# Twelve of sixteen images of a groupnorm-attention kernel moved from straight-line code into a hardware loop

## The diff under test

Image 0 stays as it is. Images 1 to 12 are now run by a hardware loop of six iterations, whose body holds two images, one for each half of the image buffer. Images 13, 14 and 15 stay written out. `run_image` gets an image number that is an expression of the loop register for the twelve, so `g = img * ROWS`, the base of every row, and every image number in an address or in a count that a wait compares with, are register expressions in them too. Each engine's program has this loop.

```diff
--- before.py
+++ after.py
@@ -215,7 +215,10 @@
                         step(g + ROWS + i // UNROLL * UNROLL, 0, i % UNROLL, par, ROWS + i)

             run_image(0, 0, True, False)
-            for img in range(1, IMAGES):
+            with eng.Fori(0, IMAGES // 2 - 2) as q:
+                for s in range(2):
+                    run_image(q * 2 + (1 + s), 1 - s, False, False)
+            for img in range(IMAGES - 3, IMAGES):
                 run_image(img, img % 2, False, img == IMAGES - 1)
```

## The program it belongs to

```python
def _gn(v, G=32, eps=1e-5):
    B_, H_, W_, C_ = v.shape
    g = v.reshape(B_, H_, W_, G, C_ // G)
    m = jnp.mean(g, axis=(1, 2, 4), keepdims=True)
    s = jnp.var(g, axis=(1, 2, 4), keepdims=True)
    return ((g - m) / jnp.sqrt(s + eps)).reshape(v.shape)

def _L0_conv_ref(x, W_qkv, b_qkv):          # H = 2 heads, c = 64
    scale = C ** 0.5
    qkv = jnp.einsum('bglc,dc->bgld', x, W_qkv) + b_qkv
    qkv = qkv.reshape(B, G, L, 3, H, c).transpose(3, 0, 1, 4, 2, 5)
    q, k, v = (qkv[0], qkv[1], qkv[2])
    score = jnp.einsum('bghlc,bghmc->bghlm', q, k) / scale
    score = jax.nn.softmax(score, axis=-1)
    out = jnp.einsum('bghlm,bghmc->bghlc', score, v)
    return out.transpose(0, 1, 3, 2, 4).reshape(B, G, L, C)

x = x + _L0_conv_ref(_gn(x), L0_conv_W_qkv, L0_conv_b_qkv)
```

## Baseline

| | |
|---|---|
| time before, median of 3 | 3926.89 us (3923.84 to 3927.83) |
| profiled execution: its time, its span | 3927.83 us, 3926.0 us |
| instructions | 146106 |
| TensorE busy | 3816.5 us (97%) |
| VectorE busy | 3766.5 us (96%) |
| ScalarE busy | 3062.5 us (78%) |
| GpSimd busy | 2453.1 us (62%) |
| DMA queues q8 and q14, kind "instruction" | 140 and 131 packets, 2.29 and 1.07 MB |
| chain that ended last, by engine | TensorE 46%, VectorE 34%, issue 13%, VectorE's queue 2%, DMA 1%, ScalarE 1% |

### Profiler output for the unedited kernel

One profiled execution on the slowest core, in us unless ns is written; L12 is line 12 of the kernel. 1 busy time (PEld: TensorE's weight loads), 2 busy tenths in 40 slices (PEclk: granted clock), 3 DMA queues, 4 the chain that ended last, 5 costly groups with the idle time before them and its releaser, 6 DMA issues.

```text
span 3926.0 us, 146106 instructions
## 1 busy us (share of the span) xinstructions
PE 3816.5 (97%) x44133; PEld 2959.7 (75%) x44133; DVE 3766.5 (96%) x7138; ACT 3062.5 (78%) x8193; POOL 2453.1 (62%) x3089
## 2 busy tenths in 40 slices
PE   3999999999999999999999999999999999999999
PEld 2777777777777777777777777777777777777777
DVE  6999999999999999999999999999999999999998
ACT  3777878787787887878778787787877878787786
POOL 1657566575665656666565665656657566576787
PEclk9999999999999999999999999999999999999999
DMA  8999999999999999999999999999999999998989
GB/s 196 209 204 216 211 205 214 204 216 211 207 212 207 212 213 209 211 207 215 211 205 212 206 215 205 210 212 206 213 206 213 212 207 213 205 207 177 176 180 177
DMA packets 2441871, 809.20 MB, mean 206 GB/s; under 512 B 2179072, under 2 KB 2441600, under 8 KB 2441600
## 3 DMA queue, kind: packets, MB, share of 16 engines
q1 hardware_dynamic: 2311040, 679.97, 89.4%
q10 hardware_dynamic: 130560, 125.86, 11.1%
HBM read 134.42 MB, written 134.22 MB: 68 GB/s over the span
## 4 chain that ended last, share of the span: by engine, by line
PE 46%; DVE 34%; issue 13%; DVEq 2%; DMA 1%; ACT 1%; POOL 0%; SPq 0%; ACTq 0%; POOLq 0%
PE s_bank L297 13%; PE qk_bank L275 13%; DVE p_lo L434 13%; DVE neg_max L427 10%; PE o_bank L313 9%; PE v_bank L285 6%; DVE bn L458 4%; PE xt_bank L267 3%; PE v_bank L282 1%; DVE rsum L446 1%; DVEq L458 1%; DVE v_lo L440 1%; DVE o_norm L453 1%; DMA pt_lo<-p_lo 1%; ACT prob L392 1%
## 5 line engine op out<-in xcount | busy, mean ns | idle before, releaser
L598 POOL TENSOR_SCALAR p_hi<-prob 128x1024 f16<-128x1024 f32 x1024 | 1107.6, 1082 | 1419.8 <-ACT prob L392 1061.8
L392 ACT ACTIVATE prob<-s_bank,neg_max 128x256 f32<-128x256 f32 x4096 | 1609.2, 485 | 217.1 <-POOL y_ring L614 95.9
L434 DVE SCALAR_TENSOR_TENSOR p_lo<-prob,p_hi 128x1024 f16<-128x1024 f32 x1024 | 1324.9, 1294 | 50.2 <-POOL p_hi L598 33.4
L427 DVE TENSOR_REDUCE neg_max<-s_bank 128x2 f32<-128x512 f32 x2048 | 1305.5, 677 | 13.0 <-PE s_bank L297 12.3
L373 ACT ACTIVATE qk<-qk_bank,b_in 128x256 f32<-128x256 f32 x2048 | 858.4, 470 | 571.5 <-PE qk_bank L275 566.0
L297 PE MATMUL s_bank<-qk 64*128 64x256 f32 x8192 | 1163.4, 402 | 1.4 <-ACT qk L373 1.1
L275 PE MATMUL qk_bank<-xc,w_norm 128*128 128x256 f32 x4096 | 1159.3, 405 | 0.0
L614 POOL TENSOR_TENSOR y_ring<-image,o_norm 128x256 f32<-128x256 f32 x1024 | 1028.6, 1005 | 4.4 <-DMA out_dram<-y_ring 3.0
L275 PEld LDWEIGHTS qk_bank<-xc,w_norm 128*128 128x128 f32 x4096 | 694.7, 189 | 392.6 <-issue 331.7
L313 PE MATMUL o_bank<-v_hi,pt_lo 128*128 128x65 f16 x8192 | 850.8, 193 | 42.6 <-issue 19.7
L297 PEld LDWEIGHTS s_bank<-qk 64*128 64x128 f32 x8192 | 706.4, 186 | 219.9 <-issue 171.9
(11 more groups left out here) (72 smaller groups left out, 2104.9 us busy)
## 6 DMA issues: line engine op xcount, KB each, us to landing
out_dram<-y_ring SPq DMA_DIRECT2D x512, 256.0 KB, 2.8
image<-in_x_dram ACTq DMA_DIRECT2D x480, 256.0 KB, 3.5
pt_hi<-p_hi SPq DMA_TRANSPOSE x1024, 3.8
pt_lo<-p_lo SPq DMA_TRANSPOSE x1024, 3.3
image<-in_x_dram SPq DMA_DIRECT2D x4, 2048.0 KB, 16.3
w_in<-in_L_conv_W_qkv_dram SPq DMA_DIRECT2D x1, 192.0 KB, 2.5
b_in<-in_L_conv_b_qkv_dram SPq DMA_DIRECT2D x3, 0.5 KB, 2.1
```

The lines of the kernel that those rows point to most:

```text
L392: ins = act.activation(prob[:, m, c:c + TOK], s_bank[m][h][:, a * TOK:(a + 1) * TOK], ACT.Exp, bias=neg_max[:, m, h, a:a + 1])
L427: dve.tensor_reduce(neg_max[:, m, h, :], s_bank[m][h][:, :].rearrange("p (a k) -> p a k", a=J), AX.X, ALU.max, negate=True).then_inc(max_d ...
L434: dve.scalar_tensor_tensor(out=p_lo[:, v % 2, :], in0=prob[:, v % 2, :], scalar=P_SCALE, in1=p_hi[:, v % 2, :], op0=ALU.mult, op1=ALU.subt ...
L598: pool.tensor_scalar(p_hi[:, v % 2, :], prob[:, v % 2, :], P_SCALE, 1.0, ALU.mult, ALU.mult).then_inc(phi_done, 1)
```

## Timing with the edit

Change in run time: +1.3%.

The changed kernel took 3974.32 us (median of 4, 3972.85 to 3979.83) against 3925.36 us for the kernel before: a ratio of 1.013, 95% interval 1.0117 to 1.0141, so 49 us slower.

The account below looks back on a forecast made before the run. The prediction took TensorE to bound most of an image and VectorE the statistics rows. It summed 3926.9 + 14 (register work) + 9 (jumps back) = 3950 us, with a range from 3920 to 4025 us.

Parts of the forecast that it names:

- Step 1: At the loop's jumps back over two images' code: six jumps, each stalling an estimated 1.5 us, 9 us in all.
- Step 2: In the 12 statistics rows, VectorE's short dependent operations can't hide register work: 144 rows at 0.1 us, 14 us.
- Step 3: In the 48 looped rows per image, the added register term costs nothing: TensorE's queue is full, the issuing queue waits anyway.
- the feared 0.1 us in each of 576 rows: Upper-end case: the added register term also costs 0.1 us in each looped row, taking the time to about 4007 us.
- Step 4: In images 1 to 12, TensorE paces most of an image, VectorE the rows carrying the next image's statistics.

## Review

### Why the direction was right and the size was wrong

**The cause.** The kernel became 49 us slower because the new loop jumps back five times over the code of two images, and each jump costs about 9.2 us at the seam between two images: 5 x 9.2 = 46 us. At the jump the code of the pass's beginning is no longer at hand. TensorE's branch took 4.3 to 4.6 us instead of the 0.22 us of its near jumps, the four other engines got their next instruction 3 to 5 us late, and fetches of code appear in those gaps. The code was fetched anew in every pass: the program holds the code of only 6 images instead of 16, and yet q8 moved 153 packets of code instead of 140. (q8 carries TensorE's code: it moved 153 packets with the loop in TensorE's program alone, and 140 with it in the four others.) With three passes of four images, so only two jumps back and the same register work, the kernel was 22.6 us slower instead of 49: the two seams with a jump took 54.5 and 54.7 us, and the others 43.6 to 44.6 us, as before.

**How the 9.2 us are made up.** In one seam TensorE stood for 4.20 us, then, five matmuls later, for 1.64 us while the next block of code came, and of the roughly 9.5 us from its restart until the clock rose again it worked 7.9 us at 1.2 GHz instead of 2.4, which loses (9.5 - 1.64) / 2 = 3.9 us. Sum: 9.8 us. The matmuls show the same: from the first score matmul after the branch to that of the next row passed 9.3 us instead of 3.66, which is the second halt and 4.0 us for the clock. The seam itself was longer by 8.7 us (53.5 against 44.8), so about 1 us is made good in the rows that follow. The clock took nearly as much as the first halt. No run kept the halt and spared the clock, so this split is read from one kernel's trace. In the kernel before, the granted clock was at 1.00 all the way from 103 to 3915 us.

**Step 1, the price of a jump, failed in size.** This is the term of the sum that was mis-sized most. The prediction took 1.5 us for each of six jumps, 9 us in all. Six passes make five jumps back, and each cost 9.2 us, 46 us in all. The 1.5 us was an estimate with no row behind it. The trace before held only near jumps, over four rows, and these are free there (TensorE's branch 0.22 us, hidden behind matmuls), so that it could not price a far one; and it was left out that a halt of TensorE for several us would also cost its clock.

The Trainium skill says, on the page "Runtime: NRT & Kernel Launch", section "Instruction fetch mechanics", that code comes in blocks of 16 KiB, fetched ahead in sequence, and that a taken branch to a target outside what the engine holds has to wait for a fetch by DMA. The trace agrees: 16 KB packets (140 packets, 2.29 MB on q8 before), and halts of 4.20 and 1.64 us with a fetch in each. The section names a window of two blocks, and beside it an instruction memory of 128 KiB for TensorE. When sixteen rows instead of four were unrolled in a loop of TensorE's program, the jump back over these 94 KB of code took at most 0.22 us in each of 16 images, which goes against a window of two blocks of 16 KiB and agrees with the larger size. Over 283 KB it halted, which agrees with both.

**Step 2, register work in the statistics rows, failed.** The prediction charged 0.1 us for each of 144 rows in which VectorE computes the next image's statistics, 14 us, because VectorE's short dependent operations couldn't hide the waits and addresses that now stand in registers. In the seams without a jump, which hold the last eight rows of an image and the first four of the next, the changed kernel needed 44.0 us on average over images 1, 3, 5, 7, 9 and 11, and the kernel before 44.7 us: no cost. The other four statistics rows took 198.6 us in sum over images 1 to 12, against 197.3 us.

The rows on which the charge leaned had been read wrong as well. On the SyncE queue 0.06 us passed between a transpose and the following store in written-out rows and 0.20 us in looped ones, and the difference, 0.14 us, was taken as the price of a wait and an address in registers. But the store's own record is shorter by as much: 0.57 us in the written-out row and 0.43 us in the looped one. In the changed kernel, in a written-out row whose base is now in a register, the queue shows (start and duration):

```profile
1256.29 1.23 SPq L235 DMA_TRANSPOSE pt_lo<-p_lo  x1
1257.72 0.43 SPq L242 DMA_DIRECT2D out_dram<-y_ring  x1
```

From the end of the transpose to the end of the store it is 0.63 us in all three. Only the way to the next transpose became longer, by 0.06 us in the median of such rows (0.19 to 0.25 us).

**Step 3, the looped rows cost nothing, held nearly.** The 32 looped rows in which VectorE measures the next image took, over images 1 to 12, 1452.7 us in sum against 1447.7 us: 5 us over 384 rows, 0.013 us per row. With the loop in TensorE's program alone it was 1448.6 us, and with the loop in the four others alone 1453.7 us, which points at the others' register work. That isn't shown: with sixteen rows unrolled in TensorE's program, and fewer register operations than before, the same rows took 1455.4 us. Either way the feared 0.1 us in each of 576 rows did not come. The 342.6 us for which the SyncE queue waited, put at 0.34 us per row, hold a single wait of 41.5 us; without it they are 0.29 us per row, which changes nothing here.

**Step 4, what paces the rows, held away from the jumps.** The prediction had TensorE pace the looped rows and VectorE the statistics rows. In the changed kernel TensorE is busy 10.00 of the 10 us from 1300 us, in looped rows, and VectorE 9.96 of the 10 us from 1240 us, in statistics rows, with TensorE at 9.50. At the five jumps TensorE's own program paced.

**Whose halt it is.** With the loop in TensorE's program alone the kernel took 3973.81 us, as with the loop in all five (3974.32 us), and the granted clock fell to 0.50 after each of the five jumps. With the loop in the four others alone it took 3954.19 us, and TensorE's clock stayed at 1.00. So TensorE's own halt and the clock behind it are enough for a loss of the same size, and the others' halts, worth about 19 us when they stand alone (five seams, 3.8 us longer each), pass in its shadow. That the two times agree within 1 us is in part chance: with TensorE's loop alone a jump cost 10.3 us and the measuring rows 1 us in all, with the loop in all five programs 9.2 us and 5 us. What one of the four others costs alone was not measured.

The two wrong terms lay on opposite sides: 14 us too much for the registers, 37 us too little for the jumps. The direction came out right because the jumps do cost time, as the prediction said. The time of 3950 us was as near as it was because one error hid a part of the other: 23 us of slowdown were forecast and 49 measured. That 3974 us lay within the stated range of 3920 to 4025 us is luck, as the upper end had been set by a cost in the looped rows that did not come.

### What to carry to other kernels

Count the jumps back over long code, and price each by what the pacing engine loses: here 9.2 us per jump over 283 KB of TensorE's code, and nothing visible for jumps over a four-row body. If the program has to be smaller, put the same images in fewer passes of a longer body (two jumps cost 23 us, five cost 49), and keep far jumps off the engine that paces the kernel where you can (30 us with the loop in the four other programs, 49 with it in TensorE's). When a trace has only near jumps, it doesn't price a far one: give that term a wide bound. When you forecast a halt of TensorE of about 4 us, as here, add what the lower clock behind it costs. And when you price an instruction by the gap before it, read its own duration too.

### What the hardware did that was not expected

- A jump over 283 KB of code cost TensorE two halts, in one seam 4.20 and 1.64 us, and 1.2 GHz until about 14 us after the branch; a jump over 94 KB of its code took 0.22 us.
- The five engines' halts at the same seam overlapped: the kernel was 49 us slower with the loop in TensorE's program alone, 30 us with it in the other four (19 of them at the jumps), 49 us with it in all five.
- Register terms in 192 written-out and 576 looped rows, 2529 more records in all, came with only 0.013 us more per measuring row.
- TensorE's share of the chain that ended last did not follow the loss: 46% in the kernel before, 46% with the whole loss (loop in TensorE's program alone), 72% with 30 us of it, 74% with 23 us and with 49 us.
